# Second attention of a two-layer block: one head at a time in full-height tiles, or two heads at once in 64-row tiles

### What is the reference?

```python
x = L0_attn_x                                    # (1, 2048, 128)
xn = _layernorm(x)
x = x + _L0_attn_ref(xn, ...) * _silu(_L0_ffn_ref(xn, ...))
xn = _layernorm(x)
g = _silu(_L1_ffn_ref(xn, ...))

# second attention: W_Q, W_K, W_V (16, 128, 64), W_O (16, 64, 128)
q = einsum('bsm,hmd->bshd', xn, W_Q) + b_Q       # k and v alike
scores = einsum('bqhd,bkhd->bhqk', q, k) / sqrt(64)
scores = where(tril, scores, -inf)
pattern = softmax(scores, axis=-1)
z = einsum('bhqk,bkhd->bqhd', pattern, v)
s = einsum('bqhd,hdm->bqm', z, W_O) + b_O
x = x + s * g
```

### Which lines change?

Two heads (`hp` is the pair) are worked on at once. Each operand holds one head in rows 0 to 63 and the other in rows 64 to 127; each matmul of scores and maxima takes 64 rows, and the two heads' matmuls stand side by side in the queue, into the two banks of one pair. A step is one key tile of both heads. A score is now four matmuls for each head: three products of parts and one of ones with rows that hold the maxima. The maxima are taken from the high parts alone. PSUM is one ring of three bank pairs for every unit of work (scores, maximum, turn, project, value, mix), one bank for the weighed values and one for the totals. The order on each engine is groups of four steps: all 64-row work (`rows_phase`), then the weighing in 64-column tiles, then the 128-row work (`whole_phase`). The totals of a chunk come from a product with a 64-column block of ones, which puts them on every partition, and the chunk's values are scaled before the mix. GpSimd adds both heads in one operation, and `prob` has six slots instead of four. Nothing is in a loop any more, nothing of the projected keys, queries and values is moved by DMA, and the values of each pair are projected in the steps of the pair before it or its own.

```diff
-        PAIRS = [(qc, j) for qc in range(NC) for j in range(2 * qc + 2)]
+        STEP = [(hp, qc, kt) for hp in range(NP) for qc in range(NC) for kt in range((qc + 1) * TC)]
+        GROUPS = STEPS // PER
...
+        TILES = [("maximum", hp, (i, b)) for hp in range(NP) for i in range(T) for b in range(i // TC + 1)]
+        MAXIMA = [8, 6, 6, 8, 8] + [PER] * (GROUPS - 10) + [0] * 5
+        WHOLE = [[("turn", 0, 2), ("value", 0, 3)],
+                 [("mix", -1, 3)],
+                 [("mix", 0, 0)],
+                 [("project", 1, 0)],
+                 [("turn", 0, 3), ("project", 1, 1)],
+                 [("mix", 0, 1), ("value", 1, 0)],
+                 [("turn", 1, 0), ("project", 1, 2)],
+                 [("mix", 0, 2), ("value", 1, 1)],
+                 [("turn", 1, 1), ("value", 1, 2)],
+                 [("project", 1, 3)]]
+
+        def rows_phase(k):
+            units = []
+            first = TC + sum(MAXIMA[:k])
+            for j in range(PER):
+                units.append(("scores", k * PER + j, None))
+                units += TILES[first + MAXIMA[k] * j // PER:first + MAXIMA[k] * (j + 1) // PER]
+            return units
...
+        BEFORE = [("project", 0, 0), ("project", 0, 1)] + TILES[0:TC] + [("value", 0, 0), ("turn", 0, 0)]
+        UNIT = BEFORE + [u for k in range(GROUPS) for u in rows_phase(k) + whole_phase(k)] + LAST
...
+        unit_both = [sh.psum[:, 2 * r:2 * r + 2, :] for r in range(RING)]
+        out_bank = bank[2 * RING]
+        side_bank = bank[2 * RING + 1]
+        def room_for(unit):
+            n = AT[unit]
+            if n >= RING:
+                wait_freed(nc.tensor, UNIT[n - RING])
+            return unit_both[n % RING]
...
         @block.gpsimd
+            for s, (hp, qc, kt) in enumerate(STEP):
+                g = hp * NC + qc
+                q0 = first_column(qc, kt)
+                sums = acc[:, g % 2, :, q0:C]
+                pool.wait_ge(exp_done, s + 1)
+                if kt == 0 and qc:
+                    pool.wait_ge(summed, s)
+                    pool.sem_inc(summed, 1)
+                    continue
+                if kt <= 1 and g >= 2:
+                    pool.wait_ge(totalled, g - 1)
+                if kt == 0:
+                    nc.gpsimd.tensor_copy(sums, prob[:, s % PR, :, :]).then_inc(summed, 1)
+                elif kt == 1 and qc:
+                    nc.gpsimd.tensor_tensor(sums, prob[:, (s - 1) % PR, :, :], prob[:, s % PR, :, :], ALU.add)\
+                        .then_inc(summed, 1)
+                else:
+                    pool.wait_ge(summed, s)
+                    nc.gpsimd.tensor_tensor(sums, sums, prob[:, s % PR, :, q0:C], ALU.add).then_inc(summed, 1)
...
         @block.tensor
+            def maximum(hp, i, c):
+                to = room_for(("maximum", hp, (i, c)))
...
+                for m in range(2):
+                    last = nc.tensor.matmul(to[:, m, 0:n], q_hi[HALF[m], i * P:(i + 1) * P],
+                                            k_hi[hp % 2][HALF[m], c * C:c * C + n], start=True, stop=not diagonal)
+                if diagonal:
+                    for half in range(2):
+                        for m in range(2):
+                            last = nc.tensor.matmul(to[:, m, n - P:n], ident_b[HALF[m], half, :],
+                                                    causal[HALF[m], half, :], start=False, stop=half == 1)
+                last.then_inc(unit_filled, 1)
+            def total(g):
+                pe.wait_ge(summed, CHUNK_LAST[g] + 1)
...
+                for m in range(2):
+                    last = nc.tensor.matmul(side_bank[HALF[m], :], sh.ones[:, 0:W], acc[:, g % 2, m, :],
+                                            start=True, stop=True)
+                last.then_inc(totalled, 1)
+            def scores(s):
+                to = room_for(("scores", s, None))
...
+                for n, (left, right) in enumerate(((k_hi[p], q_hi), (k_lo[p], q_hi), (k_hi[p], q_lo))):
+                    for m in range(2):
+                        nc.tensor.matmul(to[:, m, q0:C], left[HALF[m], keys], right[HALF[m], at],
+                                         start=n == 0, stop=False)
+                for m in range(2):
+                    last = nc.tensor.matmul(to[:, m, q0:C], ones_r[HALF[m], :], max_rows[HALF[m], at],
+                                            start=False, stop=not diagonal)
+                if diagonal:
+                    for half in range(2):
+                        for m in range(2):
+                            last = nc.tensor.matmul(to[:, m, q0 + half * W:q0 + (half + 1) * W],
+                                                    causal[HALF[m], half, :], ident_b[HALF[m], 0, 0:W],
+                                                    start=False, stop=half == 1)
+                last.then_inc(unit_filled, 1)
+            for k in range(GROUPS):
+                for unit in rows_phase(k):
+                    fill(unit)
+                if k - 1 in ENDS:
+                    total(ENDS.index(k - 1))
+                for s in range(k * PER, (k + 1) * PER):
+                    weigh(s)
+                for unit in whole_phase(k):
+                    fill(unit)
...
         @block.vector
+            def scale(g):
+                dve.wait_ge(totalled, g + 1)
+                nc.vector.reciprocal(inv[:, :], side_bank).then_inc(inv_done, 1)
+                dve.wait_ge(inv_done, g + 1)
+                dve.wait_ge(z_copied, g + 1)
+                nc.vector.tensor_tensor(z[:, g % 2, :], z[:, g % 2, :], inv[:, :], ALU.mult).then_inc(scaled, 1)
```

More of the change, by code:

```diff
@@ L1166, in _ @@
                 multiply(n)
[L1169 to L1188, removed]
 def load_heads_start(sp, a, sh):
     for m, name in enumerate(("b_K", "b_Q", "b_V")):
[L1194 to L1197, removed]
+        sp.dma_start(sh.bias_rows[:, m * P:(m + 1) * P],
+                     a["L1_attn_" + name].rearrange("(n two) d -> n (two d)", two=2)).then_inc(sh.bias_loaded, 16)
+    for m, name in enumerate(("W_K", "W_Q", "W_V")):
+        sp.dma_start(sh.w_heads[:, m, :, :], a["L1_attn_" + name].rearrange("h m d -> m h d"))\
+            .then_inc(sh.heads_loaded, 16)
 def attention1(nc, a, sh, out):
@@ L1253, in attention1 @@
[L1253 to L1286, removed]
+        HALF = [slice(0, W), slice(W, 2 * W)]
+        NP = H // 2
+        PR = 6
+        RING = 3
+        PER = TC
+        SCALE = 1.0 / math.sqrt(HD1)
+        STEP = [(hp, qc, kt) for hp in range(NP) for qc in range(NC) for kt in range((qc + 1) * TC)]
@@ new lines, in attention1 @@
+        STEPS = len(STEP)
+        GROUPS = STEPS // PER
+        LAPS = GROUPS // NP
+        CHUNK_LAST = [s for s in range(STEPS) if STEP[s][2] == (STEP[s][1] + 1) * TC - 1]
+        ENDS = [s // PER for s in CHUNK_LAST]
+        TILES = [("maximum", hp, (i, b)) for hp in range(NP) for i in range(T) for b in range(i // TC + 1)]
+        MAXIMA = [8, 6, 6, 8, 8] + [PER] * (GROUPS - 10) + [0] * 5
+        STARTING = [[("turn", 0, 1), ("project", 0, 2), ("value", 0, 1)],
+                    [("value", 0, 2)],
+                    [("turn", 0, 2), ("project", 0, 3), ("mix", 0, 0)],
+                    [("value", 0, 3), ("project", 1, 0)]]
@@ L1287, in attention1, with nth @@
+        FREED = {}
+        for r in range(RING):
+            for count, u in enumerate(u for u in UNIT[r::RING] if u[0] != "scores"):
+                FREED[u] = count + 1
+        def nth(kind, hp, c):
+            return hp * NC + c
+        wo = sb("wo", [P, NP, D])
+        bias = sb("bias", [P, 3, NP])
         row_o = sb("row_o", [P, D])
-        q_hi = [sb(f"q_hi{n}", [P, S], F32R) for n in range(2)]
-        k_both = [sb(f"k_both{n}", [P, S], F32R) for n in range(2)]
-        q_lo = [sb(f"q_lo{n}", [P, S], F32R) for n in range(2)]
+        q_hi = sb("q_hi", [P, S], F32R)
@@ L1302, in attention1 @@
-        own_tile = sb("own_tile", [TC, TC, P])
-        inv = sb("inv", [P, TC])
+        k_lo = [sb(f"k_lo{n}", [P, S], F32R) for n in range(2)]
+        max_rows = sb("max_rows", [P, S], F32R)
+        v_pair = [sb(f"v_pair{n}", [P, T, P]) for n in range(2)]
+        causal = sb("causal", [P, 2, P], BF16)
+        ident_b = sb("ident_b", [P, 2, P], BF16)
+        ones_r = sb("ones_r", [P, P], F32R)
+        prob = sb("prob1", [P, PR, 2, C])
+        acc = sb("acc", [P, 2, 2, C])
+        z = sb("z", [P, 2, C])
@@ L1418, in _ @@
-            for c in range(NC):
-                double_high(H - 1, (H - 1) % 2, c)
+            sp.dma_start(row_o[:, :], a["L1_attn_b_O"].partition_broadcast(P)).then_inc(row_loaded, 16)
+            sp.dma_start(wo[:, :, :], a["L1_attn_W_O"].rearrange("(n two) d m -> (two d) n m", two=2))\
+                .then_inc(wo_loaded, 16)
             for c in range(NC):
@@ L1557, in mix @@
-            def mix(h, qc):
-                pe.wait_ge(z_copied, h * NC + (qc + 1))
-                for j in range(TC):
```

(145 more changed lines are left out.)

491 lines of the change are left out of this document (128 added, 363 removed).

### Where does the old version spend its time?

How to read it: one execution, slowest core, us unless ns; L and a number is a source line. 1 busy time by engine, 2 the same in 40 slices (tenths; PEclk the granted TensorE clock), 3 DMA queues, 4 the chain that set the end, 5 groups by cost and what they waited for, 6 DMA issues and landing times.

```text
span 1725.5 us, 28813 instructions
## 1 busy us (share of the span) xinstructions
PE 1590.3 (92%) x9367; PEld 807.6 (47%) x9367; DVE 1095.6 (63%) x2298; ACT 791.7 (46%) x1224; POOL 677.9 (39%) x626
## 2 busy tenths in 40 slices
PE   4478899999999577999999999999999999999998
PEld 2458422222222243555555555555555555555554
DVE  5745688888888644555656655656566656556542
ACT  1024577777777524434434434434434433443433
POOL 1000000400000101275575575566566566566577
PEclk9588899999999889999999999999999999999999
DMA  4100011000000002101101101101100100100100
GB/s 162 61 0 1 32 55 64 21 2 1 1 2 1 15 1 52 51 1 39 38 13 25 38 14 24 38 14 24 38 20 18 38 24 14 38 26 12 37 1 25
DMA packets 32251, 46.64 MB, mean 27 GB/s; under 512 B 10544, under 2 KB 19760, under 8 KB 30640
## 3 DMA queue, kind: packets, MB, share of 16 engines
q1 hardware_dynamic: 32176, 45.64, 9.0%
HBM read 15.22 MB, written 5.24 MB: 12 GB/s over the span
## 4 chain that ended last, share of the span: by engine, by line
PE 53%; ACT 3%; DVE 3%; POOL 2%; issue 2%; ACTq 0%; DVEq 0%; POOLq 0%
PE psum L1553 15%; PE psum L1508 10%; PE psum L1535 8%; PE psum L1536 7%; PE psum L1573 3%; PE psum L1561 2%; PE psum L1498 2%; PE psum L1484 1%; DVE q_lo L1716 1%; ACT k_both L1652 1%; ACT prob L1671 1%; PE psum L1511 1%; PE psum L1540 1%; POOL acc L1462 1%; POOL acc L1465 1%
## 5 line engine op out<-in xcount | busy, mean ns | idle before, releaser
L1729 DVE TENSOR_REDUCE part_max<-psum 128x1 f32<-128x512 f32 (+3 forms) x640 | 384.7, 610 | 292.0 <-PE psum L1508 182.5
L1671 ACT ACTIVATE prob<-psum 128x1024 f32<-128x1024 f32 x320 | 300.7, 940 | 536.4 <-PE psum L1536 298.6
L1462 POOL TENSOR_TENSOR acc<-acc,prob 128x512 f32<-128x512 f32 (+1 forms) x256 | 292.2, 1141 | 176.8 <-ACT prob L1671 168.3
L409 DVE TENSOR_SCALAR w<-psum 128x512 f32<-128x512 f32 x512 | 328.0, 686 | 50.3 <-PE psum L321 36.1
L381 ACT ACTIVATE w<-psum 128x512 f32<-128x512 f32 x512 | 278.4, 596 | 102.6 <-PE psum L321 102.5
L1553 PE MATMUL psum<-prob,v_head 128*64 128x512 f32 (+3 forms) x1280 | 316.9, 556 | 0.5 <-ACT prob L1671 0.5
L1508 PE MATMUL psum<-k_both,q_hi 128*128 128x512 f32 (+3 forms) x640 | 265.6, 431 | 17.2 <-DVE part_max L1729 9.6
L1535 PE MATMUL psum<-q_hi,k_both 128*128 128x512 f32 (+3 forms) x640 | 281.4, 440 | 0.0
L338 PE MATMUL psum<-w,v_cols 128*32 128x512 f32 x2048 | 273.4, 607 | 0.0
L1465 POOL TENSOR_TENSOR acc<-acc,prob 128x512 f32<-128x512 f32 (+2 forms) x256 | 262.0, 1023 | 20.1
L1536 PE MATMUL psum<-q_lo,k_hi 68*128 68x512 f32 (+3 forms) x640 | 234.7, 367 | 0.0
(11 more groups left out here) (248 smaller groups left out, 1482.1 us busy)
## 6 DMA issues: line engine op xcount, KB each, us to landing
k_hi<-k_both SPq DMA_DIRECT2D x64, 128.0 KB, 2.2
q_hi<-q_hi SPq DMA_DIRECT2D x64, 128.0 KB, 2.2
v_head<-v_all SPq DMA_DIRECT2D x16, 512.0 KB, 3.0
parts_dram<-parts SPq DMA_DIRECT2D x4, 1024.0 KB, 4.7
q_rows<-parts_dram SPq DMA_DIRECT2D x32, 128.0 KB
k_rows<-parts_dram SPq DMA_DIRECT2D x32, 128.0 KB
x<-in_L_attn_x SPq DMA_DIRECT2D x4, 256.0 KB, 4.1
mask<-in_L_ffn_attention_mask SPq DMA_DIRECT2D x1, 1024.0 KB, 6.1
```

The lines of the kernel that those rows point to most:

```text
L409: nc.vector.tensor_scalar(w[:, s % WR, 2 * m + 1, :], pair_bank[n % RING][1], 0.0, None, ALU.max)\
L1462: nc.gpsimd.tensor_tensor(sums[:, q0:C], sums[:, q0:C], pair[:, 0, q0:C], ALU.add)\
L1671: nc.scalar.activation(prob[:, n % PR, :, q0:C], st_slot[n % 2][:, :, q0:C], ACT.Exp, scale=SCALE)\
L1729: nc.vector.tensor_reduce(part_max[:, i, c:c + 1], src[:, 0:n], AX_X, ALU.max)\
```

### How long did it take before?

| what | before |
|---|---|
| median of the timed runs | 1723.64 us |
| profiled execution: its time, its span | 1727.34 us, 1725.5 us |
| busy over the span: TensorE, VectorE, ScalarE, GpSimd | 1590.3, 1095.6, 791.7, 677.9 us |
| second attention: first matmul, first scores | at 652.66 us, at 712.35 us |
| 900 to 1100 us: TensorE, VectorE, ScalarE, GpSimd busy | 197.15, 119.49, 81.09, 122.89 us |
| granted TensorE clock from 700 to 1500 us | 1.00 |
| busy from 700 to 1725 us, of 1025 us, TensorE, VectorE, ScalarE, GpSimd | 1002.2, 595.3, 419.3, 636.1 us |
| chain that ended last: weighing, maxima, first and second matmul of the scores | 15%, 10%, 8%, 7% |
| the same chain: sums, mix, projection of keys and queries, of values | 3%, 2%, 2%, 1% |
| exponential of 1,024 columns on ScalarE | 1025 ns |
| matmuls of the mix and of the sums, one chunk of one head | next matmul 0.82 and 0.95 us after their start |

### Did it help?

Change in run time: -9.5%.

| what | before | after |
|---|---|---|
| median | 1724.59 us (1723.34 to 1729.88, 4 runs) | 1560.04 us (1558.36 to 1567.7, 4 runs) |
| ratio after to before | | 0.905, 95% interval 0.9019 to 0.9081 |
| span of the profiled execution | 1725.5 us | 1565.9 us |
| second attention, first matmul to end of the span | 652.66 to 1725.5: 1072.8 us | 656.70 to 1565.9: 909.2 us |

What follows compares the result with a forecast made beforehand. The prediction took TensorE to bound the second attention (98% busy from 700 us on). Its savings of 217 us, less 40 us of returning waits, took 1725 us to about 1548 us; predicted 1545 us, range 1490 to 1615.

Steps and rivals of the forecast that it cites:

- the prediction had priced this loss at 232 us: Second attention's scores: if 64-row pairs ran one after the other, 232 us more, maxima saving nothing, about 1840 us; slower 0.05.
- Row tiles overlap, so the scores keep their slots: TensorE's scores: two 128-row matmuls per head become four pairs for two heads, keeping their slots if 64-row tiles run together.
- The maxima halve, minus 64 us: TensorE's matmuls for the row maxima: 640 become 320 slots of about 0.20 us, minus 64 us.
- Fewer changes of shape, minus 50 us: TensorE's matmul order: grouping leaves about 240 of some 700 shape changes, each 0.34 us instead of 0.23; minus 50 us.
- Mix and sums, minus 26 and minus 32 us: On TensorE, the mix (0.82 us) and the sums (0.95 us) are done 32 times instead of 64.
- Fewer mask matmuls, minus 15 us: TensorE's mask matmuls: fewer of them after the change, minus 15 us.
- Head 0's preparation moves under the loop, minus 30 us: Start of the second attention: head 0's preparation, 60 us before its first scores, mostly moves under the loop; minus 30 us.
- Waits come back, plus 40 us: TensorE waiting in the second attention, on VectorE's two-head maxima and on ring slots held by projections: plus 40 us.
- the ring behind a projection: PSUM ring: slots are freed in order and a projection holds its slot several microseconds; part of the 40 us of waits.
- The other cause that was foreseen: VectorE's two-head maximum, about 1.23 us, against 1.15 us of TensorE per step of scores and maximum; part of the 40 us.
- The sum: Whole kernel: savings of 217 us less 40 us of returning waits, from 1725 to about 1548 us.

### Why was the prediction right, and which of its steps missed?

The kernel before took 1724.59 us, the one after 1560.04 us; the forecast was 1545 us with a range of 1490 to 1615, and "faster" at 0.94. **The main cause is TensorE, which set the time of the second attention before (98% busy) and still does (95%): the change takes 195.9 us of TensorE's own time away, through halved maxima, fewer changes of tile shape, and half as many mixes and sums, and gives 32.3 us back in waits, together the 163.6 us by which the stage got shorter (1072.8 to 909.2 us).** The gain stands on two heads' matmuls running at once in 64-row tiles. With all score matmuls of a step in the same 64 rows the kernel took 1748.94 us in one run, 188.9 us more and more than before the change; the prediction had priced this loss at 232 us.

- *Row tiles overlap, so the scores keep their slots.* Right. A pair of 64-row matmuls of 512 columns takes the 0.23 us of one 128-row matmul. The Trainium skill, "TensorEngine Tiling (Array Packing)", Key Properties, says that tiles operate independently and that a change of the tiling mode drains the engine; this trace agrees with the first (0.23 us for a pair). For the second it shows a price, which a drain would have: 0.34 us instead of 0.23 for the pair behind a change of shape.
- *The maxima halve, minus 64 us.* About right in size: with every maximum computed twice, which puts the 320 slots back, the added passes took 56.5 us of TensorE, 0.18 us each instead of the 0.20 of the forecast. What they are worth in the new kernel is less: it took 1592.64 us, 32.6 us more. In the comparison of before with after, maxima, projections and values together, masks apart, fell by about 78 us; what exceeds the slots no run took apart.
- *Fewer changes of shape, minus 50 us.* Right. The timeline has 724 changes before and 240 after, as forecast; 484 fewer of 0.10 us are 48 us. The rows whose slots did not change in count fell by about 60 us (weighing 48.4, scores without masks about 12); the 12 us between the two stay open. One figure in it was off: the prediction put the streaming of four weighing records at 0.85 us, which no row shows; in a row of sixteen they took 0.90. With the weighing of two steps of each group put back between the scores, 320 changes more, the kernel took 1617.73 us, 57.7 us more: about 31 us are TensorE's own time, and 25 us are new waits, which the other order brings.
- *Mix and sums, minus 26 and minus 32 us.* Right: minus 24.9 and minus 29.2 us without waits.
- *Fewer mask matmuls, minus 15 us.* Wrong. The masks' own rows took 41.6 us before and 43.1 after: the scores' masks fell by 4.9 us, but where a maximum had one mask matmul for each head, it has four for two heads, and these rose by 6.4.
- *Head 0's preparation moves under the loop, minus 30 us.* **This term failed.** The first scores do come 22.0 us after the stage's first matmul instead of 59.7. But TensorE was busy for 49 of the 60 us of that preparation, and work that only moves still takes its slots; of the 10 idle us, some 7 were the wait for constants, which stays (6.9 us before, 7.2 us after). Less than 4 us were to be had.
- *Waits come back, plus 40 us.* About right in size, in part by luck: 27.6 us became 59.9, plus 32.3. Of these 59.9 us 20.9 are the ring behind a projection, as foreseen (7.4 us before). The other cause that was foreseen did not show: VectorE's reduction of a maximum took 1.22 us, as forecast, but TensorE waited 6.8 us for it in all, where it had waited 9.6 before. Another 13 us stand at the end and were not foreseen: TensorE waits 8.8 us for the lagging GpSimd, then 4.3 us for a reciprocal of 3.36 us, and the product behind it, that stood in no term of the sum. The reciprocal also delays the freeing of a bank pair seven times, 5.8 us in all. With the reciprocal replaced by a copy the kernel took 1551.64 us, and these seven waits were gone; with GpSimd's sums halved it took 1553.68 us, and only the wait at the end was shorter. So GpSimd is beside the path until the end, and VectorE nearly so.
- *The sum.* Forecast minus 217 plus 40, measured minus 195.9 plus 32.3. Two gains that did not come, the preparation and the masks, 45 us together, were partly made up by rows that fell by more than the forecast: some 14 us in maxima, projections and values, some 10 in weighing and scores. That is luck: no step of the prediction held these 24 us.
- *The clock* stood in no term. Before, it was back at 1.00 (2.4 GHz) from 664 us on and stayed there up to 1717.5 us, behind the last weighing. After, it was 0.50 (1.2 GHz) from 664 to 668 us, just behind the 7.2 us wait for the constants, and again from 684 to 692 us, behind a stretch of 4 us (680 to 684) in which TensorE was idle for half of the time; and it was 0.50 from 1548 us on, in the wait for GpSimd at the end and behind it. The first four projection matmuls took 6.57 us (from 664.20 to 670.77), where four at full clock take twice the 1.91 us that a pair takes later; the first four weighings took 4.47 us, where four of the same widths take 2.31 later. In all, TensorE did 23 us of the stage's work at the low clock, against 5 us before. Half of the difference, 9 us, is an estimate of what it cost, which no run here took apart.

### What carries over to other kernels?

Where TensorE is the bound and an operand fills 64 of its 128 rows, put a second independent product into the other 64 rows and keep matmuls of one tile shape together; read the price of a change of shape from the distance between starts. Work that moves out of a preparation is a gain only by the idle time that it leaves behind, not by its length. And once TensorE's share is cut, look at the end of the kernel, where a lagging engine or a long operation is covered by nothing.

### What did the runs show of the hardware?

- In these runs the two row tiles went through the queue each at its own pace. With four matmuls of one tile queued ahead of four of the other, the kernel took 1559.9 us, as with the two side by side (1560.04 us), and the records show them in pairs; with the scores in one tile, a maximum in the other started 0.22 us before scores that stood ahead of it. The Trainium skill, "TensorE: Matmul & The Clock Gate", Part 3, The mechanism, says that matmuls start and end strictly in the order of the queue. The records of these two runs differ from that for matmuls of different row tiles (the order in the queue is that of the kernel's text), and the time of the first, where queue order would have left most of the overlap out, bears the records out.
- A reciprocal of 128 by 512 from PSUM takes VectorE 3.36 us, where a copy of the same size takes 0.69 us.
- VectorE's product of `z` and `inv` (128 by 512, all in SBUF) took 1.13 us on the mean of 32 in the kernel after, where GpSimd's operations have 1,024 columns, and 0.69 us where GpSimd summed one head alone, with operations half as long. The last of the 32, with GpSimd idle, took 0.69 us in the kernel after too.
- Waits cost more than their length where the granted clock fell with them: with the weighing put between the scores, the clock was at 0.50 behind a wait of 2.18 us in the middle of the stage, and a pair of 64-row matmuls of 512 columns took 0.43 us instead of 0.23. At the end of the kernel the four records of the last sums took 1.97 us behind a wait of 8.8 us (clock 0.50) and 1.08 us behind one of 0.75 us (clock 1.00).
